# One product of 192 columns in place of two of 96 for the node terms of a graph network

### What does this kernel compute?

```python
h = jnp.maximum(_layernorm(x, axis=-1), 0.0)
for i in range(2):
    h_self = h @ W1[i] + b1[i]
    h_nb = h @ W0[i] + b0[i]
    agg = jax.ops.segment_sum(h_nb[edge_src], edge_dst, num_segments=n)
    h = jnp.concatenate([h_self, agg], axis=-1) @ W2[i] + b2[i]
    h = h / jnp.std(h, axis=-1, ddof=1, keepdims=True)
x = x + h
```

### Which lines change?

The weights of both products lie side by side in one tile `wab`, and one matmul of 192 columns per block makes both. Batches have four blocks instead of five; a batch's products fill two banks of PSUM, in a ring of four slots (before: three banks for the one product and two for the other). The own rows are stored from three buffers instead of two. ScalarE copies the own rows right after it rounds the first part, and VectorE begins a batch after both copies.

```diff
+TERMS, TSLOTS, OWN = 4, 4, 3
...
-        wa = sb("wa", [D1, 2, D])
-        wb = sb("wb", [D1, 2, D])
+        wab = sb("wab", [D1, 2, 2 * D])
...
-                left = tmp("left", [P, 2, 5, D])
-                own_rows = tmp("own", [P, 2, 5, D])
-                p_g = own.enter_context(nc.psum_tensor(tag + "g", [P, 3, 512], F32))
-                p_s = own.enter_context(nc.psum_tensor(tag + "s", [P, 2, 512], F32))
...
+                left = tmp("left", [P, 2, TERMS, D])
+                own_rows = tmp("own", [P, OWN, TERMS, D])
+                p_t = own.enter_context(nc.psum_tensor(tag + "t", [P, TSLOTS, TERMS // 2, 512], F32))
...
+                batches = -(-SB // TERMS)
...
-                    n = min(5, SB - 5 * b)
-                    whole = n if 5 * b + n < SB else n - 1
-                    return ([(P, 0, whole)] if whole else []) + ([(LAST, whole, n)] if whole < n else [])
+                    n = min(TERMS, SB - TERMS * b)
+                    if n == TERMS:
+                        return [(P, 0, n)]
+                    return [(P if TERMS * b + i < SB - 1 else LAST, i, i + 1) for i in range(n)]
+
+                def spread(t):
+                    return t.rearrange("p (k i) f -> p k i f", i=2) if t.shape[1] == TERMS else t
+
+                def terms(rows, b, first, last, part):
+                    return spread(g3[0:rows, TERMS * b + first:TERMS * b + last, part * D:(part + 1) * D])
+
+                def fresh(rows, b, first, last, part):
+                    slot = p_t[0:rows, b % TSLOTS, :, 0:4 * D].rearrange("p k (i f) -> p k i f", i=2)
+                    cols = slice(part * D, (part + 1) * D)
+                    return slot[:, :, :, cols] if last - first == TERMS else slot[:, first // 2, first % 2:first % 2 + 1, cols]
...
-                        if b >= 3:
-                            pe.wait_ge(left_done, b - 2)
+                        if b >= TSLOTS:
+                            pe.wait_ge(left_done, b - TSLOTS + 1)
+                            pe.wait_ge(own_kept, b - TSLOTS + 1)
                         for rows, first, last in pieces(b):
                             for i in range(first, last):
-                                at = (5 * b + i) * P
-                                m = pe.matmul(p_g[0:rows, b % 3, i * D:(i + 1) * D],
-                                              feat[:, at:at + rows], wb[:, layer, :], start=True, stop=True)
+                                at = (TERMS * b + i) * P
+                                m = pe.matmul(p_t[0:rows, b % TSLOTS, i // 2, i % 2 * 2 * D:(i % 2 + 1) * 2 * D],
+                                              feat[:, at:at + rows], wab[:, layer, :], start=True, stop=True)
                         m.then_inc(made, 1)
-                        if b >= 2:
-                            pe.wait_ge(own_kept, b - 1)
-                        for rows, first, last in pieces(b):
-                            for i in range(first, last):
-                                at = (5 * b + i) * P
-                                m = pe.matmul(p_s[0:rows, b % 2, i * D:(i + 1) * D],
-                                              feat[:, at:at + rows], wa[:, layer, :], start=True, stop=True)
-                        m.then_inc(own_made, 1)
...
-                                i = act.activation(terms(rows, b, first, last, 0),
-                                                   fresh(rows, b, first, last), ACT.Copy)
-                            i.then_inc(high_done, 1)
+                                act.activation(terms(rows, b, first, last, 0),
+                                               fresh(rows, b, first, last, 0), ACT.Copy)
+                            if b >= OWN:
+                                act.wait_ge(own_out[b % OWN], 16 * (b // OWN))
+                            for rows, first, last in pieces(b):
+                                i = act.activation(spread(own_rows[0:rows, b % OWN, first:last, :]),
+                                                   fresh(rows, b, first, last, 1), ACT.Copy)
+                            i.then_inc(own_kept, 1)
                         if b >= 1:
                             act.wait_ge(left_done, b)
                             for rows, first, last in pieces(b - 1):
                                 i = act.activation(terms(rows, b - 1, first, last, 1),
-                                                   left[0:rows, (b - 1) % 2, first:last, :], ACT.Copy)
+                                                   spread(left[0:rows, (b - 1) % 2, first:last, :]), ACT.Copy)
                             i.then_inc(mid_done, 1)
-                        if b < batches:
-                            act.wait_ge(own_made, b + 1)
-                            if b >= 2:
-                                act.wait_ge(own_out[b % 2], 16 * (b // 2))
-                            for rows, first, last in pieces(b):
-                                i = act.activation(own_rows[0:rows, b % 2, first:last, :],
-                                                   p_s[0:rows, b % 2, first * D:last * D]
-                                                   .rearrange("p (i f) -> p i f", f=D), ACT.Copy)
-                            i.then_inc(own_kept, 1)
...
-                            dve.wait_ge(high_done, b + 1)
+                            dve.wait_ge(own_kept, b + 1)
                             if b >= 2:
                                 dve.wait_ge(low_done, b - 1)
                             for rows, first, last in pieces(b):
-                                i = dve.tensor_tensor(left[0:rows, b % 2, first:last, :],
-                                                      fresh(rows, b, first, last),
+                                i = dve.tensor_tensor(spread(left[0:rows, b % 2, first:last, :]),
+                                                      fresh(rows, b, first, last, 0),
...
-                                         own_rows[0:rows, b % 2, first:last, :]).then_inc(own_out[b % 2], 16)
-                            stored[b % 2] += 16
+                                         own_rows[0:rows, b % OWN, first:last, :]).then_inc(own_out[b % OWN], 16)
+                            stored[b % OWN] += 16
```

More of the change, by code:

```diff
@@ L400, in _ @@
                     act.wait_ge(w_mul, 1)
-                    for n, to in enumerate((wa[:, 0, :], wa[:, 1, :], wb[:, 0, :], wb[:, 1, :], wu_sum[:, :])):
+                    for n, to in enumerate((wab[:, 0, D:2 * D], wab[:, 1, D:2 * D], wab[:, 0, 0:D],
+                                            wab[:, 1, 0:D], wu_sum[:, :])):
                         act.activation(to, p_w[:, n, 0:D], ACT.Copy).then_inc(w_out, 1)
@@ L741, in tmp @@
                     return own.enter_context(nc.sbuf_tensor(tag + name, shape, dt))
-                left = tmp("left", [P, 2, 5, D])
-                own_rows = tmp("own", [P, 2, 5, D])
-                p_g = own.enter_context(nc.psum_tensor(tag + "g", [P, 3, 512], F32))
-                p_s = own.enter_context(nc.psum_tensor(tag + "s", [P, 2, 512], F32))
-                (cleared, made, high_done, left_done, mid_done, low_done, own_made, own_kept, rows_out) = names(
-                    *(tag + n for n in ("cleared", "made", "high_done", "left_done", "mid_done",
-                                        "low_done", "own_made", "own_kept", "rows_out")))
@@ L750, in node_terms @@
-                own_out = [names(tag + f"own_out{k}")[0] for k in range(2)]
-                batches = -(-SB // 5)
+                left = tmp("left", [P, 2, TERMS, D])
+                own_rows = tmp("own", [P, OWN, TERMS, D])
+                p_t = own.enter_context(nc.psum_tensor(tag + "t", [P, TSLOTS, TERMS // 2, 512], F32))
+                (cleared, made, left_done, mid_done, low_done, own_kept, rows_out) = names(
+                    *(tag + n for n in ("cleared", "made", "left_done", "mid_done",
+                                        "low_done", "own_kept", "rows_out")))
@@ L752, in node_terms @@
+                own_out = [names(tag + f"own_out{k}")[0] for k in range(OWN)]
+                batches = -(-SB // TERMS)
                 block = own.enter_context(nc.Block())
                 def pieces(b):
-                    n = min(5, SB - 5 * b)
-                    whole = n if 5 * b + n < SB else n - 1
-                    return ([(P, 0, whole)] if whole else []) + ([(LAST, whole, n)] if whole < n else [])
+                    n = min(TERMS, SB - TERMS * b)
+                    if n == TERMS:
+                        return [(P, 0, n)]
+                    return [(P if TERMS * b + i < SB - 1 else LAST, i, i + 1) for i in range(n)]
@@ L829, in _ @@
                                 i = dve.tensor_tensor(terms(rows, b - 1, first, last, 2),
-                                                      left[0:rows, (b - 1) % 2, first:last, :],
+                                                      spread(left[0:rows, (b - 1) % 2, first:last, :]),
```

(14 more changed lines are left out.)

### What does the profiler show before the change?

The page is one execution under the profiler, slowest core; times in us unless marked ns, Lnnn a source line. Parts: engine busy times, 40 slices in busy tenths (PEclk is TensorE's granted clock), DMA queues, the critical chain, the costliest instruction groups (busy, mean ns, idle before and its releaser), DMA issues.

```text
span 7078.4 us, 137981 instructions
## 1 busy us (share of the span) xinstructions
PE 6338.0 (90%) x37124; PEld 5513.3 (78%) x37125; DVE 3789.5 (54%) x14356; ACT 2506.3 (35%) x4837; POOL 4846.0 (68%) x4914
## 2 busy tenths in 40 slices
PE   2089999999989999979999999999999999999998
PEld 1078888888877777758888888888888888888887
DVE  6648888888622333334555555555555555555554
ACT  3047777777511111112323323323323333323323
POOL 1237777777357777747777777777777777777776
PEclk9569999999889999975555555555555555555555
DMA  4246666666578888853333333333333333333332
GB/s 155 78 154 222 225 225 223 221 219 219 187 263 299 300 301 300 300 176 94 94 94 94 94 94 94 94 95 94 94 95 94 94 94 94 94 94 94 94 94 79
DMA packets 503097, 1083.22 MB, mean 153 GB/s; under 512 B 270630, under 2 KB 362159, under 8 KB 463839
## 3 DMA queue, kind: packets, MB, share of 16 engines
q0 software_dynamic: 210096, 453.88, 23.6%
q1 hardware_dynamic: 219514, 594.77, 22.9%
q10 hardware_dynamic: 73074, 29.50, 1.5%
HBM read 778.76 MB, written 302.16 MB: 153 GB/s over the span
## 4 chain that ended last, share of the span: by engine, by line
POOL 42%; issue 13%; POOLq 0%; DMA 0%; PE 0%; DVE 0%; DVEq 0%; ACT 0%; SPq 0%; ACTq 0%
POOL g_got L1927 42%; POOLq L1923 0%; POOLq L180 0%; DMA g_idx<-idx_dram 0%; PE g_seg L2030 0%; DMA g_got<-rows_p,g_idx 0%; DMA g_x_row<-x_mid 0%; DMA out<-g_row 0%; DVEq L1936 0%; ACT L2054 0%; POOLq L1899 0%; DVE g_sums L1939 0%; SPq L429 0%; DVE g_row L2113 0%; PE g_node L2002 0%
## 5 line engine op out<-in xcount | busy, mean ns | idle before, releaser
L1927 POOL DMA_INDIRECT g_got<-rows_p,g_idx x3125 | 2961.5, 948 | 1020.5 <-issue 1020.5
L2020 PE MATMUL g_edge<-w_edge,g_attr 32*128 32x192 f32 (+2 forms) x7500 | 2360.1, 500 | 30.9 <-DMA g_attr<-in_edge_t 30.9
L2020 PEld LDWEIGHTS g_edge<-w_edge,g_attr 32*128 32x128 f32 x7500 | 2044.8, 327 | 98.2 <-issue 74.7
L2030 PEld LDWEIGHTS g_seg<-g_hot,g_msg 128*97 128x97 f32 x6250 | 1067.1, 280 | 574.9 <-DVE g_sums L1939 345.2
L2120 DVE TENSOR_TENSOR g_got<-g_got,g_edge 128x960 f32<-128x960 f32 x625 | 721.1, 1154 | 1448.8 <-DMA g_got<-rows_p,g_idx 1442.6
L2030 PE MATMUL g_seg<-g_hot,g_msg 128*97 128x32 f32 x6250 | 1142.8, 350 | 268.3 <-DVE g_sums L1939 256.2
L2065 ACT ACTIVATE g_got<-g_got 128x480 f32<-128x480 f32 x625 | 376.6, 603 | 2727.0 <-DVE g_got L2120 2727.0
L926 POOL DMA_INDIRECT a_z_got<-g_rows,a_z_src x816 | 946.5, 1160 | 264.6 <-issue 230.7
L882 ACT ACTIVATE blk<-a_build 128x784 bf16<-128x784 f32 x1184 | 967.4, 824 | 420.4 <-PE a_build L877 416.9
L926 POOL DMA_INDIRECT b_z_got<-g_rows,b_z_src x816 | 774.3, 949 | 438.1 <-issue 217.6
L1277 PE MATMUL a_y<-g,blk 128*128 128x288 bf16 x7252 | 1065.3, 285 | 0.2 <-ACT blk L882 0.2
(11 more groups left out here) (272 smaller groups left out, 4608.4 us busy)
## 6 DMA issues: line engine op xcount, KB each, us to landing
blocks_a<-blk SPq DMA_DIRECT2D x148, 1568.0 KB
blk<-blocks_a SPq DMA_DIRECT2D x148, 1568.0 KB
g_got<-rows_p,g_idx POOLq DMA_INDIRECT x3125
g_attr<-in_edge_t SPq DMA_DIRECT2D x625, 80.0 KB
g_rows<-g SPq DMA_DIRECT2D x38, 360.0 KB
a_z_got<-g_rows,a_z_src POOLq DMA_INDIRECT x816
b_z_got<-g_rows,b_z_src POOLq DMA_INDIRECT x816
y_rows<-t_own SPq DMA_DIRECT2D x38, 240.0 KB
```

Of the source, the lines that this page charges most:

```text
L1927: pool.indirect_dma_start(got[:, k, t * pitch:t * pitch + width], None, table, bass.IndirectOffsetOnAxis(idx[:, at:at + 1], axis=0))\
L2020: i = pe.matmul(p_edge[:, RING3[k], a:b], edge[:, k, t * P:(t + 1) * P], w_edge[:, a - first:b - first], start=True, stop=True)
L2030: i = pe.matmul(p_seg[:, 0:WIN], msg[:, k, t, :], hot[:, k, t, :], start=t == 0, stop=t == TPC - 1)
```

### How long did it take before?

| what | value |
|---|---|
| median of three runs | 7079.78 us (7075.95 to 7084.49) |
| the profiled execution's own time | 7080.23 us |
| span of the profile | 7078.4 us |
| TensorE busy | 6338.0 us (90%) |
| GpSimd busy | 4846.0 us (68%) |
| VectorE busy | 3789.5 us (54%) |
| ScalarE busy | 2506.3 us (35%) |
| mean granted TensorE clock | 0.689 of full |
| DMA | 1083.22 MB, mean 153 GB/s |

### Did it help?

Run time went down by 0.98%.

The changed kernel takes 7010.46 us (median of 4 runs, 7008.43 to 7014.35) against 7079.32 us before (4 runs): ratio 0.9902, interval 0.989 to 0.9915. That is 69 us less, and outside the predicted range of 7022 to 7050 us.

A forecast was written before the change was run, and what follows sets the result against it. The prediction took TensorE at half clock to bound both node_terms calls: 0.21 us less a block over 98 blocks gives 21 us a layer, 42 us in all, so 7038 us, range 7022 to 7050.

The forecast's parts named there:

- what bounded the stage: Both calls of node_terms: TensorE bounds them, busy 83.70 of 85 and of 87 us at half the full clock.
- the price of a wide pass at half clock: In node_terms, a pass of 192 columns takes 0.320 us, one of 96 0.213; 42 us less in all.
- The drain: At the end of node_terms, the last batch drains as before, within a microsecond.
- a rise of the clock: In node_terms, longer passes raise TensorE's granted clock above half; time near 7010 us, one chance in twelve.
- the rest should fit: In node_terms, copies and VectorE operations take less than TensorE's 2.56 us a batch; stores' DMA share rises to about 0.61.
- The other flank: In node_terms, at a raised clock ScalarE sets some 1.9 us a batch; near 7010 us, one chance in twelve.

### Why was the prediction wrong?

**The main cause.** The change gained 69 us (7079.32 to 7010.46) and not 42, because the wide product took TensorE's granted clock in `node_terms` from 0.50, where it had been all through the stage, to 1.00 (the stages' means are 0.85 and 0.86, since the first microseconds still run at 0.50, and it is 0.50 again for some microseconds after TensorE waited 1.7 us for a free slot of PSUM, and behind the last product). At half clock the wide product alone gives some 40 us; the other 30 or so are an estimate of what the clock adds, the difference between this and the 69 measured. Three runs carry this. With the product put back to two of 96 columns the clock was 0.50 and the kernel took 7080.29 us. With two products of 128 columns, as many passes and weight loads as with two of 96 and a third more columns, the clock was 1.00 and the kernel took 7010.56 us. With the product of 192 columns over 32 of the 97 rows (a kernel that leaves out 65 of the 97 terms of every sum) the clock stayed at 0.50 and the kernel took 7034.5 us, 39.6 us less than before on that chip. Why these shapes get the full clock and the others do not, no run here shows.

**Right: what bounded the stage, and the price of a wide pass at half clock.** The prediction took 0.320 us for a pass of 192 columns from the edge products, against 0.213 for one of 96, and so 42 us for both layers. The run over 32 rows, which kept the half clock, had 196 passes in 63.05 us, 0.32 each, and gained 39.6 us. The products took 20.65 us less a layer, as forecast (83.70 to 63.05). The drain was forecast to stay the same within a microsecond: from the last product to the end of the stage it went from 5.1 to 6.5 us in that run, which is what is missing to 42 us, and to 11.0 us in the changed kernel, where the stores had fallen behind.

**Wrong: the clock, and this is the step that failed.** The prediction took TensorE to stay at half clock and gave a rise of the clock one chance in twelve, since 14 us of edge passes in a row had stayed at half clock. Those rows were true and the wrong analogue. The edge products use 32 rows of the array (their form is 32x192) and mix in passes of 128 and 64 columns, and the node products use 97. The run that gave the node products 32 rows, with every pass at 192 columns and no gap for 63 us, stayed at 0.50 like the edge products. Rows from a product of another shape gave the right duration at a given clock, and said nothing on which clock would be granted. The trace before also held passes of exactly the changed shape, 146 of 97 rows and 192 columns at line 1719, but two at a time between bfloat16 products (six records from 2560 to 2600 us, where the granted clock was 1.00); they could have raised the chance of a full clock, not settled it. The Trainium skill's page "TensorE: Matmul & The Clock Gate", section "What's actually happening", says that the default state is the throttled one and that activity of the engine releases it. The two levels agree with this case (0.50 and 1.00), but busy time as the profile counts it does not tell them apart: TensorE was busy in 83.70 of 85 us before, at 0.50, and in 20.00 of 20 us at 1.00 with two products of 128 columns. There the measurement decides.

**Half right: "the rest should fit".** The prediction let the stores rise to a DMA share of 0.61 and saw no wait in them. At the half clock that held: the run over 32 rows had a share of 0.65 to 0.66 in its steady part and no copy waited for a store. At the full clock the products come faster than the stores can leave. ScalarE waits 23.1 us for own buffers in both layers together, and a batch takes 1.66 us at best, 1.81 on average with the stalls, instead of the 1.30 that it takes while the buffers are free. A batch stores 288 and 192 KB, 491,520 bytes, which in 1.66 us is 296 GB/s; the profile has 298 GB/s from 394 to 402 us. With six buffers the stores moved 290 to 294 GB/s and the stage took 52.7 us instead of 53.4, so buffers beyond three hardly help; the rate of these stores is the floor. What limits that rate, no run tells: with other transfers the kernel before moved 323 GB/s between 2000 and 2100 us.

**The other flank hit the time for another reason.** For a full clock the prediction named 7010 us, by ScalarE at some 1.9 us a batch. That the time came out is luck. No row gave 1.9 us: ScalarE was busy for 32.38 us over 98 blocks before, 1.32 us for four of them, and its copies did go at 1.30 us a batch; the stores hold them at 1.81 on average. The third own buffer, which the prediction gave no weight, is part of it: with two buffers the kernel took 7033.75 us, some 2.34 us a batch, because a buffer is free only when its store has landed. At half clock the same buffer was worth nothing, as the run with two products of 96 columns (7080.29 us, no copy waiting for a store) shows.

### What carries over to other kernels?

A change of a matmul's shape can change the granted clock as well as the number of passes; where a stage of float32 products runs at 0.50 under a TensorE that never rests, forecast the stage at both levels, and take evidence on the level only from an unbroken run of products of the same columns and the same rows. When the clock doubles, ask at once what comes next: here the stores, which had a share of half the DMA engines' time, became the limit, and a third buffer that was worth nothing at half clock became worth 23 to 27 us. If a narrow product runs at half clock, computing columns twice to widen it is a cheap trial.

### What did the runs show that was not expected?

- Work added made the kernel faster: two products of 128 columns, 64 of them computed twice, took 7010.56 us, and two of 96, with nothing twice, 7080.29 us.
- The granted clock went with the number of contraction rows, in the two numbers that were run: at 192 columns a pass, 0.50 with 32 rows (63 us without a gap) and 1.00 with 97, at an equal number of passes and weight loads.
- The stage's stores, in runs of 384 and 576 bytes, moved 290 to 298 GB/s where they were the limit. Two buffers were too few for that (202 GB/s from 370 to 410 us, landing in 2.7 us, the median); with three they landed in 3.3 us, and six made them land in 5.2 us and the stage only 0.7 us shorter.
